# An attention pair loop written out on VectorE, ScalarE and GpSimd, with waits for constant counts carried by the instructions

## The chip, the cores and the metric

The kernel runs on one core of one Trainium2 chip. The metric is the time of one execution on the device in microseconds (us); lower is better. The core's engines run streams of instructions of their own: TensorE (PE in the rows, its weight loads PEld), VectorE (DVE), ScalarE (ACT), GpSimd (POOL) and SyncE (SP, which issues the DMAs here). They meet only through semaphores. A name with a q behind it (DVEq) is that engine's sequencer, which reads the stream and handles waits, register operations and branches itself.

## The reference

Eight images and eight texts go through one early-fusion transformer layer in fp32. Tokens are made from image patches and joined with 128 text tokens each (192 tokens per sample, 12 tiles of 128). Then come attention with 16 heads, and a feed-forward layer with a dense part and a part that picks experts by product keys:

```python
h = _L0_tok_ref(x, ...)                      # layernorm, 768 -> 256, layernorm
h = jnp.concatenate([h, txt], axis=1)        # (8, 192, 256)
h = h + attn(_layernorm(h))                  # 16 heads of 64, 2 null keys, alibi, causal
h = h + ffn(_layernorm(h))
# attn: q = l2norm(xn @ Wq) * q_scale; k likewise; out = softmax(8 q k^T + slope * bias) v; out @ Wout
# ffn:  dense = silu(h @ W_up.T) @ W_down.T
#       top-8 of 64 keys on two axes, top-8 of their 64 sums, w = silu(h . down_embed[i] * softmax), sum w * up_embed[i]
```

## The kernel before

There are three stages. A prologue of some 60 us loads the weights, makes the tokens and starts the first attention units. The attention runs over 32 units: 4 groups of 2 samples each, times 8 pairs of heads. The code calls a unit a pair and numbers it k = 8 g + m, with the group g and the pair of heads m. The feed-forward stage then runs over the 12 tiles, one step each; its first work is already threaded into the last four pairs (k = 28 to 31, the code's tile 0 to 3).

The order of the work is written out by hand for each engine. Each engine has its own list for a pair, and the pairs overlap: while TensorE finishes pair k, the scores of k + 2 and the projections of k + 4 are under way.

- TensorE (`pair` under `block.tensor`): projections of k + 4 (L1258), transposes of the first half of the probabilities (L1289), values of k + 1 (L1268), transposes of the second half, transposes of queries and keys (L1314), scores of k + 2 in two halves (L1279), probabilities times values in two halves (L1302). The second half of the scores waits for `a_pT`, the copy of the second half of the transposed probabilities out of PSUM. TensorE's 32 pairs are written out in Python and wait for constant counts.
- VectorE: `row_min` (L634, scores plus bias and the row's minimum), `divide` of the first half (L647, L652), `qk_scale` (L625), `probs_copy` (L642), `divide` and `probs_copy` of the second half, `qk_norms` (L619).
- GpSimd: `inv_norms` (L357, L359), `pair_bias` of the first head (L374), `null_keys` (L364), `pair_bias` of the second head (L374), `null_values` (L370); with m = 7 `operand_v` ahead of these (L448, L450).
- ScalarE: the exponentials (L953), copies out of PSUM, squares.

On VectorE, ScalarE and GpSimd groups 0 to 2 are one loop of the hardware with three iterations of 8 pairs (L832, L1126, L463). Counts that they wait for there depend on the loop's register. Group 3 is written out with constant counts on all engines. The feed-forward stage has the steps -1, 0 and 9 to 12 written out and 1 to 8 in a loop of two steps.

VectorE and GpSimd wait in many places through a helper, which makes the wait an instruction of its own that also counts up a semaphore nobody reads:

```python
        def wait_alone(engine, semaphore, value, name):

            engine.wait_ge(semaphore, value)
            engine.sem_inc(passed[name])
```

A plain `wait_ge` for a constant, with no such increment behind it, is put by the compiler on the next instruction, as far as that has room for it.

## Time and profile before

| | |
|---|---|
| median of 3 runs | 610.59 us (609.38 to 611.42) |
| the profiled execution, its own time | 610.77 us |
| its span, first to last instruction | 608.7 us |
| mean granted TensorE clock, as a share of full speed | 0.983 |
| TensorE busy | 574.3 us, 94% of the span |
| VectorE busy | 533.6 us, 88% |
| ScalarE busy | 457.0 us, 75% |
| GpSimd busy | 438.2 us, 72% |

The span is what the profile's views cover; the execution's own time is 2.1 us longer. Line numbers are those of the kernel before.

### The profile page before, as it was taken

The numbers are of one execution on the slowest core, as the hardware profiler recorded it, in microseconds if no ns is written. First come the engines' busy times: TensorE is split into PE (matmuls) and PEld (weight loads), VectorE is DVE, ScalarE is ACT, GpSimd is POOL, SyncE is SP. The second block draws the span as 40 slices with busy tenths as digits, with TensorE's granted clock in tenths as the row PEclk, the third lists the DMA queues.
The fourth block names the chain that finished last, engine by engine and source line by source line (L and its number), as shares of the span: only waits on it lengthen the run. The fifth ranks groups of instructions, "written<-read, shape, count | busy, mean of one in ns | idle before, by whom it ended". The sixth has DMA issues, their size and how long they took to land.

```text
span 608.7 us, 14366 instructions
## 1 busy us (share of the span) xinstructions
PE 574.3 (94%) x4273; PEld 472.7 (78%) x4273; DVE 533.6 (88%) x1733; ACT 457.0 (75%) x1376; POOL 438.2 (72%) x510
## 2 busy tenths in 40 slices
PE   4898999999999999999998699999999999999978
PEld 3787899988998888998865467777777777777766
DVE  4977899989998999999879889999999999999873
ACT  2787999888897988988773766866866866866932
POOL 6667567766677666776617388798798788789871
PEclk9998999999999999999997989999999999999999
DMA  8930000000000000000002100100100101000000
GB/s 271 365 145 0 3 2 2 3 3 1 2 2 3 2 2 2 2 1 4 1 2 69 36 13 23 36 20 15 34 25 10 34 30 64 0 9 10 0 10 17
DMA packets 14462, 19.35 MB, mean 32 GB/s; under 512 B 1458, under 2 KB 12226, under 8 KB 13636
## 3 DMA queue, kind: packets, MB, share of 16 engines
q1 hardware_dynamic: 14404, 18.64, 9.1%
q8 instruction: 29, 0.48, 0.3%
q14 instruction: 29, 0.24, 0.1%
HBM read 12.87 MB, written 1.57 MB: 24 GB/s over the span
## 4 chain that ended last, share of the span: by engine, by line
PE 79%; DVE 8%; ACT 4%; POOL 3%; issue 3%; DMA 1%; SPq 0%; DVEq 0%; ACTq 0%; POOLq 0%
PE psum L1258 13%; PE psum L1460 7%; PE psum L1330 6%; PE psum L1486 6%; PE psum L1279 6%; PE psum L1480 6%; PE psum L1302 5%; PE psum L1268 5%; PE psum L1349 5%; PE psum L1289 5%; PE psum L1343 4%; PE psum L1314 3%; PE psum L1467 3%; PE psum L1214 2%; PE psum L1474 2%
## 5 line engine op out<-in xcount | busy, mean ns | idle before, releaser
L473 POOL TENSOR_TENSOR pxy<-epx 128x1024 f32<-128x1024 f32 x48 | 90.5, 1905 | 0.2 <-ACT epx L993 0.2
L374 POOL TENSOR_TENSOR pbias<-dist,slope 96x292 f32<-96x292 f32 x64 | 69.5, 1087 | 21.9 <-POOL kT L364 9.6
L487 POOL TENSOR_TENSOR wh<-wh 128x1024 f32<-128x1024 f32 x34 | 80.3, 2363 | 6.4 <-DVE wh L855 5.5
L359 POOL TENSOR_TENSOR rn<-rn,half 128x12 f32<-128x12 f32 x32 | 73.4, 2293 | 2.7
L855 DVE SCALAR_TENSOR_TENSOR wh<-psum,gsil 128x1024 f32<-128x1024 f32 x48 | 58.2, 1216 | 12.1 <-PE psum L1467 5.1
L1258 PE MATMUL psum<-Wq_sb,xnT_all 128*128 128x128 f32 x384 | 62.1, 285 | 1.4 <-ACT xnT_all L1071 1.1
L953 ACT ACTIVATE up_sb<-up_sb,rowmin 96x98 f32<-96x98 f32 (+1 forms) x128 | 51.7, 406 | 13.1 <-DVE rowmin L634 13.1
L1258 PE MATMUL psum<-Wkv_sb,aT_all 128*128 128x128 f32 x384 | 59.0, 277 | 0.0
L953 ACT ACTIVATE S<-S,rowmin 96x98 f32<-96x98 f32 (+1 forms) x128 | 51.7, 407 | 8.3 <-DVE rowmin L634 8.2
L1258 PEld LDWEIGHTS psum<-Wq_sb,xnT_all 128*128 128x128 f32 x384 | 51.1, 194 | 5.2 <-issue 1.7
L840 DVE TENSOR_TENSOR pxy<-psum,pxy 128x2048 f32<-128x2048 f32 x24 | 53.7, 2279 | 0.0
L1137 ACT ACTIVATE gsil<-pxy,rz 128x1024 f32<-128x1024 f32 x48 | 51.4, 1144 | 1.2 <-DVE pxy L840 1.2
L1460 PEld LDWEIGHTS psum<-fT,Wup_sb 128*128 128x128 f32 x384 | 47.0, 200 | 6.0 <-issue 5.0
L1258 PEld LDWEIGHTS psum<-Wkv_sb,aT_all 128*128 128x128 f32 x384 | 51.0, 193 | 0.0
L1268 PE MATMUL psum<-Wkv_sb,aTv 128*128 128x128 f32 x384 | 49.0, 277 | 0.6 <-ACT xnT_all L1071 0.6
L1460 PE MATMUL psum<-fT,Wup_sb 128*128 128x128 f32 x384 | 47.2, 284 | 0.6 <-ACT oT L1037 0.6
L1268 PEld LDWEIGHTS psum<-Wkv_sb,aTv 128*128 128x128 f32 x384 | 45.4, 192 | 0.8 <-issue 0.8
L357 POOL TENSOR_SCALAR rn<-ss 128x12 f32<-128x12 f32 x32 | 8.0, 250 | 52.1 <-DVE ss L619 50.4
L1480 PE MATMUL psum<-Wdn_sb,act 128*128 128x256 f32 x192 | 45.0, 385 | 0.5 <-ACT act L1132 0.5
L1349 PE MATMUL psum<-down_sb,fT 128*128 128x512 f32 x96 | 43.2, 592 | 0.0
L1279 PE MATMUL psum<-kT,qT 64*96 64x98 f32 (+1 forms) x512 | 42.5, 301 | 0.0
L1480 PEld LDWEIGHTS psum<-Wdn_sb,act 128*128 128x128 f32 x192 | 36.8, 193 | 6.9 <-ACT act L1132 0.6
(164 smaller groups left out, 1565.9 us busy)
## 6 DMA issues: line engine op xcount, KB each, us to landing
oTs<-oT SPq DMA_DIRECT2D x8, 512.0 KB, 3.5
Wkv_sb<-Wkv SPq DMA_DIRECT2D x2, 1024.0 KB, 11.7
oT<-patches SPq DMA_DIRECT2D x4, 384.0 KB, 6.0
out<-hid SPq DMA_DIRECT2D x12, 128.0 KB, 1.7
Wq_sb<-Wq SPq DMA_DIRECT2D x1, 1024.0 KB, 8.7
Wout_sb<-Wout SPq DMA_DIRECT2D x1, 1024.0 KB, 13.5
Wup_sb<-WupT SPq DMA_DIRECT2D x1, 1024.0 KB, 15.0
down_sb<-downT SPq DMA_DIRECT2D x1, 1024.0 KB, 16.2
```

Of the source, the lines that this page charges most:

```text
L359: nc.gpsimd.tensor_tensor(rn[:], rn[:], half[:, 0:4 * TPG], ALU.pow).then_inc(a_rn, 1)
L374: nc.gpsimd.tensor_tensor(pbias[:, hh, :], dist[:], slope[:, bass.ds(m * 2 + hh, 1)].broadcast_to([QB, SC]), ALU.mult).then_inc(a_bias, 1)
L473: nc.gpsimd.tensor_tensor(pxy[:, h], e[:, h * EX:(h + 1) * EX].unsqueeze(2).broadcast_to([P, EX, NKEY]), e[:, RH * EX + h * NKEY:RH * EX + ...
L487: nc.gpsimd.tensor_tensor(wh[:, into, :], wh[:, into, :], wh[:, other, :], ALU.add).then_inc(f_sum, 1)
L855: nc.vector.scalar_tensor_tensor(out=wh[:, h, :], in0=psum[:, at * 512:at * 512 + EXPERTS], scalar=0.0, in1=gsil[:, h].rearrange("p x y -> ...
L953: nc.scalar.activation(S[s][:, b, hh, lo:lo + cnt], S[s][:, b, hh, lo:lo + cnt], ACT.Exp, bias=rowmin[:, b, hh, q:q + 1], scale=-1.0, accu ...
L1258: last = mm(bank[t // 2][:, ((t % 2) * 2 + j) * P:((t % 2) * 2 + j + 1) * P], lhs[:, c, g * TOK + t * P:g * TOK + (t + 1) * P], w[:, c, m ...
L1268: last = mm(bank[2][:, t * P:(t + 1) * P], aTv[:, c, t * P:(t + 1) * P], Wkv_sb[:, c, m * P + INNER:(m + 1) * P + INNER], start=(c == 0), ...
L1279: last = mm(bank[3 + 2 * b + hh][0:QB, at:at + cnt], qT[lo:lo + DH, s, b * N + q * QB:b * N + (q + 1) * QB], kT[lo:lo + DH, s, b, 0:cnt], ...
L1349: last = mm(bank[2 + k][:], fT[:, slot, c, :], down_sb[:, c, k * 512:(k + 1) * 512], start=(c == 0), stop=(c == DC - 1))
L1460: last = mm(bank[4 + k][:, j * P:(j + 1) * P], Wup_sb[:, c, f * P:(f + 1) * P], fT[:, slot, c, :], start=(c == 0), stop=(c == DC - 1))
L1480: mm(bank[home][:, 0:DIM], act[:, slot, k, :], Wdn_sb[:, k, :], start=(k == 0), stop=False)
```

## The change

The three hardware loops over groups 0 to 2 become Python loops, so that all 32 pairs stand written out on every engine, with constant counts. The helper leaves out its increment where the count is a constant; the wait then goes to the instruction behind it. In the feed-forward loop, whose counts are registers' values, the helper does what it did. TensorE's and SyncE's streams are the same as before.

```diff
@@ -213,7 +213,8 @@
         def wait_alone(engine, semaphore, value, name):
 
             engine.wait_ge(semaphore, value)
-            engine.sem_inc(passed[name])
+            if not isinstance(value, int):
+                engine.sem_inc(passed[name])
 
@@ -460,7 +461,7 @@
-            with pool.Fori(0, GROUPS - 1) as g:
+            for g in range(GROUPS - 1):
                 group(g * PAIRS, g, False)
             group((GROUPS - 1) * PAIRS, GROUPS - 1, True)
             negatives(0)
@@ -829,7 +830,7 @@
-            with dve.Fori(0, GROUPS - 1) as g:
+            for g in range(GROUPS - 1):
                 group(g, False)
             group(GROUPS - 1, True)
             dve.wait_ge(a_oT, GROUPS * PAIRS + 1)
@@ -1123,7 +1124,7 @@
-            with ac.Fori(0, GROUPS - 1) as g:
+            for g in range(GROUPS - 1):
                 group(g, False)
             group(GROUPS - 1, True)
```

First place: GpSimd, one pair inside the loop before. The rows on L215 and L358 are register operations that work out a count to wait for; `rn` are the inverse norms, `pbias` the bias, `kT` and `V` take the null keys and values. The increments of the helper are not printed.

```order
L357 TENSOR_SCALAR rn<-ss 128x12 [waits a_ss]
L358 ISA
L359 TENSOR_TENSOR rn<-rn,half 128x12 [waits a_rn]
L215 REGISTER_ALU
L215 ISA [waits a_rn]
L374 TENSOR_TENSOR pbias<-dist,slope 96x292 [waits a_min]
L364 COPY kT<-nullkT 128x2 x2
L215 REGISTER_ALU [waits a_nk]
L374 TENSOR_TENSOR pbias<-dist,slope 96x292 [waits a_min]
L370 COPY V<-nullv 2x128 [waits a_oT]
L370 COPY V<-nullv 2x128
```

The same engine and pair after the change, whose lines are one further down:

```order
L358 TENSOR_SCALAR rn<-ss 128x12 [waits a_ss,a_nv]
L360 TENSOR_TENSOR rn<-rn,half 128x12 [waits a_rn]
L375 TENSOR_TENSOR pbias<-dist,slope 96x292 [waits a_min,a_rn]
L365 COPY kT<-nullkT 128x2 x2
L375 TENSOR_TENSOR pbias<-dist,slope 96x292 [waits a_min,a_nk]
L371 COPY V<-nullv 2x128 [waits a_oT]
L371 COPY V<-nullv 2x128
```

The work and its order are the same. The register operations are gone, and the waits for GpSimd's own results (`a_rn`, `a_nk`) stand with the instruction behind them, no longer ahead of it.

Second place: VectorE, before, where the loop over groups ends and the written-out group begins (in the first two iterations the branch goes back from here to the loop's start):

```order
L642 COPY up_sb<-psum 98x576 [waits a_trp]
L618 REGISTER_ALU
L619 TENSOR_REDUCE ss<-sq 128x12 [waits a_sq]
L832 REGISTER_ALU
L832 COMPARE_AND_BRANCH
L634 ISA up_sb,rowmin<-psum,pbias 96x98 [waits a_bias,a_sc]
```

After the change the same place, and every other passage from a group to the next, reads so:

```order
L643 COPY up_sb<-psum 98x576 [waits a_trp]
L620 TENSOR_REDUCE ss<-sq 128x12 [waits a_sq]
L635 ISA up_sb,rowmin<-psum,pbias 96x98 [waits a_sc,a_bias]
```

The branch and the register operations are gone. VectorE's stream as a whole grows from 831 to 1248 such rows, GpSimd's from 335 to 403.

## Rows read from the trace of the kernel before

**Rows 1.** The page: the span, busy time by engine, and TensorE's granted clock in tenths

```profile
span 608.7 us, 14366 instructions
...
PE 574.3 (94%) x4273; PEld 472.7 (78%) x4273; DVE 533.6 (88%) x1733; ACT 457.0 (75%) x1376; POOL 438.2 (72%) x510
...
PEclk9998999999999999999997989999999999999999
```

**Rows 2.** Stretches: from:to, length, busy time of each engine, clock, DMA

```profile
74.41:258.85 184.44, 183.16 (x1895) 165.03 (x1893) 165.85 (x661) 163.97 (x573) 128.99 (x182) 1.00 0.01 2
250.51:258.85 8.34, 8.34 (x89) 7.50 (x87) 7.60 (x31) 7.46 (x26) 5.67 (x8) 1.00 0.01 3
158.37:166.58 8.21, 8.21 (x89) 7.50 (x87) 7.47 (x31) 7.40 (x26) 6.05 (x8) 1.00 0.00 1
124.29:133.37 9.08, 8.42 (x88) 7.51 (x86) 7.16 (x31) 6.74 (x25) 5.84 (x8) 1.00 0.00 1
191.58:200.64 9.06, 8.43 (x88) 7.52 (x87) 7.17 (x31) 6.75 (x25) 5.81 (x8) 1.00 0.01 3
258.85:291.91 33.06, 33.06 (x346) 30.00 (x344) 30.11 (x121) 29.83 (x104) 22.96 (x32) 1.00 0.01 2
291.91:332.56 40.65, 36.36 (x269) 27.75 (x268) 33.61 (x138) 25.25 (x99) 19.71 (x30) 0.94 0.05 14
466.64:489.32 22.68, 22.65 (x116) 17.02 (x115) 21.66 (x58) 16.33 (x41) 19.38 (x16) 1.00 0.07 23
```

**Rows 3.** The weight loads of the scores: start, duration, idle time before and its releaser

```profile
258.17 0.42 PEld L1279 LDWEIGHTS psum<-kT,qT 64*96 64x96 f32 x8 [0.21 <-DVE up_sb L642]
...
165.40 0.93 PEld L1279 LDWEIGHTS psum<-kT,qT 64*96 64x96 f32 x16 [0.17 <-issue]
```

**Rows 4.** Timeline of VectorE, second divide in a loop pair and a written-out pair

```profile
256.00 1.46 DVE L652 TENSOR_SCALAR S<-S,rrec 96x98 f32<-96x98 f32 x4
...
272.60 1.39 DVE L652 TENSOR_SCALAR S<-S,rrec 96x98 f32<-96x98 f32 x4
```

**Rows 5.** Timeline of GpSimd in the same two pairs, and its next inverse norms

```profile
255.34 0.30 POOL L364 COPY kT<-nullkT 128x2 f32<-128x2 f32 x2
255.99 0.67 POOL L374 TENSOR_TENSOR pbias<-dist,slope 96x292 f32<-96x292 f32 x1 [0.34 <-POOL kT L364]
...
271.94 0.30 POOL L364 COPY kT<-nullkT 128x2 f32<-128x2 f32 x2
272.52 0.67 POOL L374 TENSOR_TENSOR pbias<-dist,slope 96x292 f32<-96x292 f32 x1 [0.28 <-POOL kT L364]
...
275.71 0.25 POOL L357 TENSOR_SCALAR rn<-ss 128x12 f32<-128x12 f32 x1 [1.83 <-DVE ss L619]
276.04 2.29 POOL L359 TENSOR_TENSOR rn<-rn,half 128x12 f32<-128x12 f32 x1
```

**Rows 6.** Timeline of VectorE and TensorE where the loop begins its second iteration

```profile
123.48 0.94 DVE L619 TENSOR_REDUCE ss<-sq 128x12 f32<-128x768 f32 x1
125.86 0.26 DVE L634 CUSTOM_DVE_ANT_0 up_sb<-psum,pbias 96x98 f32<-96x98 f32 x1 [1.45 <-issue]
...
130.89 0.70 PE L1289 MATMUL psum<-ident,S 96*98 96x96 f32 x6 [0.66 <-DVE pTs L642]
```

**Rows 7.** Loop instructions of the sequencers there: ns min/median/max, first to last start

```profile
L832 DVEq COMPARE_BRANCH  x1: 68/68/68, 122.6 to 122.6; - x1
L832 DVEq FUSED_REGOPS  x1: 92/92/92, 125.5 to 125.5; - x1
...
L1126 ACTq COMPARE_BRANCH  x1: 45/45/45, 127.1 to 127.1; - x1
L1126 ACTq FUSED_REGOPS  x1: 68/68/68, 127.3 to 127.3; - x1
```

**Rows 8.** Timeline of VectorE, the first feed-forward statistics inside pair 28

```profile
296.81 0.42 DVE L658 TENSOR_TENSOR hid<-hid,psum 128x256 f32<-128x256 f32 x1 [0.55 <-PE psum L1330]
297.38 0.43 DVE L662 BATCH_NORM_STATS2 fst<-hid 128x6 f32<-128x256 f32 x1
```

## The prediction

> **What bounds the kernel now.** I read the page first. TensorE is busy in 94% of the span, ahead of VectorE with 88%, and its granted clock is full except in two short places [rows 1]. Whatever the change saves on the other engines therefore counts only where TensorE waits for them. So the next view is the table of stretches, cut at the start of each pair's first product of probabilities and values on TensorE (L1302), which gives the length of a pair [rows 2].
>
> It has five kinds of stretch. The 22 intervals from pair 1 to pair 23, all in the hardware loops, take 184.44 us. A plain one takes 8.34 us; there are 17 like it, 8.33 us on the mean. The interval that ends at m = 4 takes 8.21 us, three times. Where the loop goes from one iteration to the next, twice, it takes 9.08 and 9.06 us. Check: 17 x 8.33 + 3 x 8.21 + 9.08 + 9.06 = 184.4. The last group, which is written out already but still has the helper's increments, needs 33.06 us for 4 pairs of the same work, 8.27 each. A feed-forward step takes 22.68 us with TensorE busy for 22.65 of them: nothing that is saved elsewhere can shorten steps 1 to 8, and their stream is not changed anyway.
>
> Why is a loop pair longer than 8.21? TensorE's own view shows one place: the second half of the scores waits 0.21 us for the copy of the transposed probabilities by VectorE, and in the 8.21 us pair its 16 weight loads follow each other without that wait [rows 3]. I take 8.21 as the length of a pair in which TensorE waits for nobody. What makes VectorE late is the second divide, four small instructions that take 1.46 us in the loop pair and 1.39 us in the written-out one [rows 4]. Beside it GpSimd makes the second bias, from 255.99 to 256.66 and from 272.52 to 273.19 [rows 5]; the divide begins with or just behind it and is stretched until the bias is through. So the bias's start decides. It stands behind the two copies of the null keys, with 0.34 us of idle time in the loop and 0.28 us written out [rows 5]. These 0.06 us less are the 0.07 us that the divide loses and the 0.06 us by which the pair is shorter. This is a chain of cause that I can carry on.
>
> **The change part by part.**
>
> *Waits carried, and no register operations, in a plain pair.* GpSimd's bias has its own `a_nk` to wait for, which now stands on the instruction. What that costs is to be seen at the inverse norms: L357 ends at 275.96, and L359, which carries its wait for L357, starts at 276.04, a gap of 0.08 us [rows 5]. The second bias then comes 0.34 - 0.08 = 0.26 us earlier than in the loop and 0.20 us earlier than in the last group. TensorE's remaining wait is 8.34 - 8.21 = 0.13 us in the loop and 8.27 - 8.21 = 0.06 us in the last group, both less than that. So it goes entirely, and TensorE is late next: pairs of 8.21. I do not count a gain below 8.21, since no row has one. The same gap in front of the first bias gives nothing that I count: TensorE doesn't wait behind it.
>
> *The loop's end.* At the branch VectorE's sequencer takes the jump at 122.6 and handles the next instruction, at the loop's start, at 125.5, 2.8 us later; ScalarE's goes on after 0.2 us [rows 7]. VectorE had work queued, so that 1.45 us of it are seen as idle time between L619 and the first row minimum, with nothing that the profile shows to wait for [rows 6]. TensorE pays with 0.66 us of idle time ahead of L1289 [rows 6] and a pair of 9.08 instead of 8.34. With the branch gone the next instruction is simply the next in the stream. Both passages become plain pairs.
>
> The Trainium skill, page "Runtime: NRT & Kernel Launch", section "Instruction fetch mechanics", says that instructions are fetched ahead in sequence only, that a taken branch to a target outside the two blocks held must fetch first and stalls, and that going on over a block's edge is mostly hidden. VectorE's row agrees with the first; that ScalarE's branch took 0.2 us fits a target that was still held, which no row can show. By that page a straight stream saves the two stalls, as the rows do.
>
> The sum for pairs 1 to 23: 184.44 - 22 x 8.21 = 184.44 - 180.62 = **3.82 us**. Of it 18.14 - 2 x 8.21 = 1.72 are the two passages and 2.10 the plain pairs. For pairs 24 to 27: 33.06 - 4 x 8.21 = **0.22 us**.
>
> *Pairs 28 to 31 and the first step.* Here TensorE is busy for 36.36 of 40.65 us [rows 2], so that 4.3 us are waits in which the others' chains count. The helper's waits for VectorE's own results cost 297.38 - 297.23 = 0.15 us each [rows 8], GpSimd's 0.28; carried, I take 0.08 for either from [rows 5]. By the code there are 14 of them in this stretch (statistics, mean, norm, candidates, ranks). About half can lie on the path, at some 0.1 us each: **0.7 us**. The bounds are 0, if all lie beside other work, and 1.4.
>
> *Prologue and steps -1, 0 and 9 to 12.* The same kind of gap, a dozen times on chains that only partly end in a wait of TensorE: in the steps TensorE is nearly always busy. I take **0.4 us**, bounds 0 and 0.8.
>
> *What it adds.* Nothing is computed more. VectorE, ScalarE and GpSimd read a longer stream instead of repeating one. I put that at nothing, because the last group is such a stream on all four engines and its four pairs, at 8.27, are the even ones [rows 2]. Uncovered, a hole would cost what the passages do, 0.75 us of TensorE's time each.
>
> Together 3.82 + 0.22 + 0.7 + 0.4 = 5.1 us. The span goes from 608.7 to 603.6, the execution from 610.77 to 605.6. The median before lies 0.2 below the profiled execution, so the forecast is **605.4 us**.
>
> **The rivals.**
>
> *Pairs stay at the last group's length.* If the bias's start is not what decides, or another wait ends 0.06 us later (the copy must also wait for TensorE's transposes), the pairs come to 8.27: 184.44 - 22 x 8.27 = 2.5 us, nothing for pairs 24 to 27, and little of the small terms. For it speaks that 8.27 is measured for written-out code and 8.21 only for one pair in eight. Against it, the step from 0.34 to 0.28 moved the pair by just as much. It gives 610.6 - 2.5 = 608.1, or 607.5 with some of the rest. Chance 0.2.
>
> *Only the passages count.* TensorE is busy for 8.34 of 8.34 us in a plain pair [rows 2]; if that is its own pace, the waits of the others are hidden and only 9.08 + 9.06 - 2 x 8.34 = 1.5 us go: 609.1 us, no change that can be told. Against it is the 0.21 us wait in [rows 3]. Chance 0.08.
>
> *The longer stream starves VectorE.* The hole of 2.8 us at the branch shows that fetching can be exposed on this engine. If the straight stream ran dry as well wherever VectorE needs a new piece of it, each hole would cost TensorE 0.75 us. To be slower by 0.3% (1.8 us) they must eat the 5.1 us first: (5.1 + 1.8) / 0.75 = 9 holes. With ten the time is 605.4 + 7.5 = 612.9. Against it: none in the written-out group, on which VectorE's instructions are as many per pair. Chance 0.04.
>
> *The clock.* In the stretch from 291.91 on the granted clock is 0.94 on the mean [rows 2], that is 12% of it at the lower of the two levels (1.2 GHz in place of 2.4), after TensorE had stood idle. That costs up to 0.12 x 40.65 / 2 = 2.4 us. Other idle times there can take that away or double it: 603.0 or 607.8. I leave it in the range. The chance that it decides is 0.08.
>
> **How the numbers follow.** The forecast has 0.6: all of its pairs at 8.21 and some of the small terms. With least and most of these it reaches from 610.6 - 4.0 = 606.6 to 610.6 - 6.2 = 604.4, and the runs before lie within 1 us on either side of their median. With the rival at 607.5 to 608.1 and the clock at 603.0, 603.3 to 608.2 holds 8 in 10. A measurement of this kernel tells 0.3%, 1.8 us, from no change. Faster than 608.8 are the forecast, the first rival and nearly all of the clock's: 0.88. Within 0.3%: the passages alone and a rest, 0.09. Slower: 0.03.
>
> **What would show it.** In the profile after: no idle time of 1.45 us on VectorE ahead of a row minimum between groups, and pairs 8 to 9 and 16 to 17 as long as the others; GpSimd's second bias within 0.1 us behind the null keys; no wait of TensorE's scores for L642; pairs of 8.21; steps of 22.68 unchanged. It is wrong if the gap in front of the bias shrinks and the pair stays at 8.27 or above, if VectorE shows idle time put down to issue in the middle of a group, or if the stretch behind pair 27 grows.

## The result, and the profile after

The changed kernel takes 602.7 us (median of 4 runs, 600.45 to 603.1), the kernel before beside it 610.95 us (4 runs, 609.38 to 611.42). The ratio is 0.9862, with a 95% interval of 0.9831 to 0.9892: 8.25 us less, where 5.1 were forecast. The forecast's range ended at 603.3 and missed the time by 0.6 us. The side was right, the size was not. A miss of 0.6 us is within chance: two later medians of the same kernel, 603.8 and 603.26, lie on either side of that bound.

The profiled execution of the changed kernel took 600.45 us, the shortest of its four, and so overstates the gain. Its page answers to [rows 1]:

```profile
span 598.7 us, 13626 instructions
...
PE 567.9 (95%) x4273; PEld 472.4 (79%) x4273; DVE 525.2 (88%) x1733; ACT 457.5 (76%) x1376; POOL 443.5 (74%) x510
...
PEclk9999999999999999999997789999999999999999
```

740 instructions are gone (14366 to 13626), none of them counted as busy. VectorE is busy for 8.4 us less with the same 1733 instructions, and TensorE for 6.4 us less with the same 4273: it is their durations that went down, TensorE's in part by its clock, as the end of this section shows.

The stretches, cut at the same product as [rows 2] (now L1303; every line number has moved by one): from:to, length, busy time of TensorE, its weight loads, VectorE, ScalarE and GpSimd, granted clock, DMA share and GB/s.

```profile
70.08:250.48 180.40, 180.40 (x1895) 166.81 (x1893) 159.50 (x664) 164.49 (x573) 133.50 (x182) 1.00 0.01 2
242.28:250.48 8.20, 8.20 (x89) 7.58 (x87) 7.22 (x33) 7.46 (x27) 5.96 (x8) 1.00 0.01 2
250.48:283.28 32.80, 32.80 (x347) 30.33 (x345) 28.89 (x123) 29.88 (x105) 23.60 (x32) 1.00 0.01 2
457.94:480.62 22.68, 22.65 (x115) 17.01 (x114) 21.66 (x57) 16.34 (x41) 19.38 (x16) 1.00 0.08 23
```

Pairs 1 to 23 went from 184.44 to 180.40 us and pairs 24 to 27 from 33.06 to 32.80. Every one of these 26 intervals is 8.20 us now, those between groups too; 22 x 8.20 = 180.4. A feed-forward step is unchanged at 22.68.

The chain inside a pair, in the timeline of GpSimd, VectorE and the weight loads (start, duration, line, operation, idle time before it and its releaser), answers to [rows 3 to 5]:

```profile
255.07 0.30 POOL L365 COPY kT<-nullkT 128x2 f32<-128x2 f32 x2
255.45 0.67 POOL L375 TENSOR_TENSOR pbias<-dist,slope 96x292 f32<-96x292 f32 x1
255.97 1.06 DVE L653 TENSOR_SCALAR up_sb<-up_sb,rrec 96x98 f32<-96x98 f32 x4
...
257.51 0.92 PEld L1280 LDWEIGHTS psum<-kT,qT 64*96 64x96 f32 x16 [0.17 <-issue]
```

The second bias stands 0.08 us behind the copies (255.37 to 255.45) instead of 0.34 behind them, and starts 0.52 us ahead of the divide instead of with it. The divide takes 1.06 us where it took 1.46, and the 16 weight loads of the scores follow each other without the 0.21 us wait.

Where the first group ends, VectorE has no hole; this answers to [rows 6]:

```profile
118.23 0.94 DVE L620 TENSOR_REDUCE ss<-sq 128x12 f32<-128x768 f32 x1
119.09 0.25 DVE L635 CUSTOM_DVE_ANT_0 up_sb<-psum,pbias 96x98 f32<-96x98 f32 x1
```

From the first such product of pair 0 to that of pair 31, the kernel before needs 261.05 us and the changed one 255.97: 5.08 us less. It is made of 0.24 for pair 0, 4.04 for pairs 1 to 23, 0.26 for 24 to 27 and 0.53 for 28 to 31. This is nearly the whole sum of the forecast, with nothing yet behind pair 31. The remainder was there:

```profile
580.40:601.66 21.26, 17.96 (x107) 14.82 (x106) 14.09 (x15) 9.14 (x15) 12.18 (x6) 0.92 0.02 7
590.59:594.00 3.41, 3.41 (x13) 2.66 (x12) 0.00 (x0) 1.82 (x3) 0.00 (x0) 0.50 0.00 0
```

These are the last step of the kernel before (from the step's first residual sum on VectorE to the next such sum) and a stretch within it at the lower clock, 1.2 GHz. In the changed kernel the same step is

```profile
572.06:591.65 19.59, 16.29 (x107) 13.62 (x106) 14.09 (x14) 9.15 (x15) 12.20 (x6) 1.00 0.02 8
582.03:585.44 3.41, 3.41 (x20) 2.65 (x20) 1.08 (x2) 2.29 (x4) 0.00 (x0) 1.00 0.00 0
```

1.67 us shorter, with the same 107 products in it, and 20 instead of 13 of them in 3.41 us behind the wait. Both kernels wait there equally long, as TensorE's timeline shows, first of before, then of after:

```profile
586.73 1.67 PE L1480 MATMUL psum<-Wdn_sb,act 128*128 128x256 f32 x7
590.36 1.79 PE L1474 MATMUL psum<-ident,wh 128*128 128x128 f32 x8 [1.96 <-POOL wh L487]
```

```profile
578.82 1.24 PE L1481 MATMUL psum<-Wdn_sb,act 128*128 128x256 f32 x5
582.03 1.09 PE L1475 MATMUL psum<-ident,wh 128*128 128x128 f32 x8 [1.96 <-POOL wh L488]
```

TensorE stands idle for 1.96 us in both. Before, the clock fell 0.23 us behind that idle time; after, it did not. That is a difference which no instruction of the change explains.

The same happens a second time, ahead of pair 0, whose first product starts at 65.89 before and at 61.80 after. TensorE's timeline and the stretch up to that product, of before and then of after:

```profile
54.85 1.51 PE L1222 MATMUL psum<-ident,oT 128*128 128x128 f32 x6 [1.92 <-DVE oT L585]
...
54.85:65.89 11.04, 10.29 (x82) 9.50 (x82) 8.41 (x32) 7.98 (x27) 6.03 (x8) 0.85 0.01 1
```

```profile
52.32 0.85 PE L1223 MATMUL psum<-ident,oT 128*128 128x128 f32 x6 [1.93 <-DVE oT L586]
...
52.32:61.80 9.48, 8.72 (x83) 7.93 (x83) 7.86 (x32) 7.88 (x27) 6.05 (x8) 1.00 0.00 0
```

At the end of an idle time of the same length the clock of the kernel before falls, at 54.70, for 3.41 us, and it needs 1.56 us more; after, the clock stays up. The other 2.5 us of the 4.09 lie ahead of this place, and no run shows their cause. Nor is this the change's: of all the profiles the four without the early low stretch begin pair 0 at 61.80 to 62.03 us, and the sixteen with it at 63.69 to 66.69, kernels with the old and the changed prologue among both.

Around the first feed-forward step the sign is the other one. Each kernel has two low stretches from pair 31 on, of 6.8 and 6.8 us before and of 6.8 and 10.2 us after. From pair 31 to the beginning of the last step the changed kernel needs 0.84 us more, so that of the 1.67 us only 0.83 are left in all that follows pair 31.

### The profile page after: what moved, and what is told of

The parts are those of the page before. It is cut to its first block, busy times and chain, and to the rows that moved or that the text cites. A ratio compares the mean times of both kernels' runs of the same rounds, so it can differ in the third digit from the quotient of the medians.

```text
span 598.7 us, 13626 instructions
## 1 busy us (share of the span) xinstructions
PE 567.9 (95%) x4273; PEld 472.4 (79%) x4273; DVE 525.2 (88%) x1733; ACT 457.5 (76%) x1376; POOL 443.5 (74%) x510
## 4 chain that ended last, share of the span: by engine, by line
PE 86%; DVE 6%; POOL 4%; ACT 2%; issue 1%; DMA 0%; DVEq 0%; POOLq 0%; ACTq 0%
PE psum L1259 14%; PE psum L1461 7%; PE psum L1269 7%; PE psum L1487 6%; PE psum L1331 6%; PE psum L1481 6%; PE psum L1303 6%; PE psum L1280 6%; PE psum L1350 6%; PE psum L1290 5%; PE psum L1344 4%; PE psum L1315 3%; PE psum L1468 3%; PE psum L1475 2%; PE psum L1215 2%; POOL wh L488 1%
## 5 line engine op out<-in xcount | busy, mean ns | idle before, releaser
L375 POOL TENSOR_TENSOR pbias<-dist,slope 96x292 f32<-96x292 f32 x64 | 75.9, 1187 | 7.7 <-DVE rowmin L635 3.0
L358 POOL TENSOR_SCALAR rn<-ss 128x12 f32<-128x12 f32 x32 | 8.0, 251 | 55.6 <-DVE ss L620 54.0
L1487 PE MATMUL psum<-up_sb,wT 128*128 128x256 f32 x176 | 41.1, 384 | 0.0
## 6 DMA issues: line engine op xcount, KB each, us to landing
Wkv_sb<-Wkv SPq DMA_DIRECT2D x2, 1024.0 KB, 10.2
```

The costliest lines, as they stand in the source:

```text
L375: nc.gpsimd.tensor_tensor(pbias[:, hh, :], dist[:], slope[:, bass.ds(m * 2 + hh, 1)].broadcast_to([QB, SC]), ALU.mult).then_inc(a_bias, 1)
L1487: last = mm(bank[home][:, 0:DIM], lhs[:, e, :], up_sb[:, e, :], start=False, stop=(e == EC - 1))
```

## The experiments

Theory of the pairs: three causes, the passages, the register arithmetic and the helper's increments, as the forecast has them. Theory of the rest: the last step's clock. The rival to both was a saving elsewhere, outside the pairs.

**The parts of the change, on one chip.** The kernel before beside these four: 610.0 us, 17 runs.

The changed kernel itself, once more.

> The changed kernel once more, beside the kernel before. The pairs were 8.20 us in its profile, which with the two passages gives 4.5 us; the measured gain was 8.25. Theory A (the rest is real: the carried waits also shorten the prologue and the tail, together by some 3 us): again 7.5 to 9 us faster, and every execution's span at least 7 us shorter. Theory B (the rest is how the granted clock and the first loads fell in a few executions): between 4.5 and 7 us faster, with spans of one kernel that lie 1 to 3 us apart and go with the clock.

603.8 us (602.4 to 605.36), ratio 0.9898 (0.987 to 0.9926), 6.2 us less, as theory B has it. Pairs of 8.20, last step 19.59 at the full clock. Pair 0 began at 66.69 this time and the profiled execution took 605.36. Of the 10.0 us between the first two profiles 4.1 thus lay ahead of pair 0, which is chance, and 5.9 behind its start.

Only the loops written out, the increments kept:

```
-            with pool.Fori(0, GROUPS - 1) as g:
+            for g in range(GROUPS - 1):
...
-            with dve.Fori(0, GROUPS - 1) as g:
+            for g in range(GROUPS - 1):
...
-            with ac.Fori(0, GROUPS - 1) as g:
+            for g in range(GROUPS - 1):
```

> All pairs written out, the helper's increments kept everywhere, so that every wait of the helper stays an instruction of its own. Pairs as in the last group before, 8.27 us, and no passage of 9.07: 184.44 - 22 x 8.27 = 2.5 us less, 3 with the first pair. If the bias's start is what decides, GpSimd's gap ahead of the second bias is 0.28 and TensorE's scores still wait for L642 by 0.06. Rival (the register operations on VectorE were the cost): pairs of 8.20 already here, 4.5 us less. Theory A and B both give no more than the pairs.

603.84 us (600.49 to 605.24), ratio 0.9892 (0.9859 to 0.9924), no passages, and every pair 8.27:

```profile
253.06 0.30 POOL L364 COPY kT<-nullkT 128x2 f32<-128x2 f32 x2
253.64 0.67 POOL L374 TENSOR_TENSOR pbias<-dist,slope 96x292 f32<-96x292 f32 x1 [0.28 <-POOL kT L364]
253.72 1.40 DVE L652 TENSOR_SCALAR S<-S,rrec 96x98 f32<-96x98 f32 x4
255.83 0.42 PEld L1279 LDWEIGHTS psum<-kT,qT 64*96 64x96 f32 x8 [0.15 <-DVE up_sb L642]
```

This is the last group's pair of [rows 4, 5], now everywhere: the gap of 0.28, the divide of 1.40, and a wait of TensorE that is smaller but still there. The rival, pairs of 8.20, is refuted. The time is 6.2 us below the kernel before, though, where 3 were expected. Its last step was 19.60 us at the full clock as well. 26 pairs at 0.07 us more should still make it 1.8 us slower than the changed kernel, and it is not. The profile shows where they came back, in the interval from pair 30 to pair 31. First the changed kernel's second divide there and GpSimd's products beside it, then this kernel's:

```profile
311.29 4.25 DVE L653 TENSOR_SCALAR up_sb<-up_sb,rrec 96x98 f32<-96x98 f32 x4
...
311.46 3.78 POOL L474 TENSOR_TENSOR pxy<-epx 128x1024 f32<-128x1024 f32 x2
```

```profile
318.25 2.59 DVE L652 TENSOR_SCALAR up_sb<-up_sb,rrec 96x98 f32<-96x98 f32 x4
...
318.82 3.78 POOL L473 TENSOR_TENSOR pxy<-epx 128x1024 f32<-128x1024 f32 x2
```

The four small divides, 0.91 us when nothing is beside them, take 4.25 us where GpSimd's two products begin 0.17 us behind their start, and 2.59 where they begin 0.57 us behind it. One by one, the divides that are slow end just behind a product: in the changed kernel the second and third end at 313.48 and 315.31, the products at 313.37 and 315.24, while in this kernel three divides were through when the first product began, and only the fourth was held up, to 320.84 behind a product's end at 320.73. TensorE waits for them with the last pair's transposes: the interval was 8.96 us in place of 10.61.

Only the increments dropped, the loops kept (in the loops the counts are register values, so there the program stays as it was):

```
             engine.wait_ge(semaphore, value)
-            engine.sem_inc(passed[name])
+            if not isinstance(value, int):
+                engine.sem_inc(passed[name])
```

> The three loops kept, the increments left out where the count is a constant (prologue, last group, written-out feed-forward steps). Loop pairs stay at 8.33 and the passages at 9.07; pairs 24 to 27 come to 8.20, 0.3 us less. Theory A: prologue and tail bring some 3 us more, so about 3.5 us faster. Theory B: they bring less than 1 us, so at most 1.3 us faster.

610.1 us (604.45 to 611.89, 12 runs), ratio 0.999 (0.9963 to 1.0017): no change that can be told. Within this one kernel the profile shows both kinds of pair side by side, the last of the loop and the first written out:

```profile
251.49:259.83 8.34, 8.34 (x88) 7.50 (x86) 7.60 (x31) 7.47 (x26) 5.67 (x8) 1.00 0.01 3
259.83:268.03 8.20, 8.20 (x88) 7.58 (x86) 7.46 (x32) 7.38 (x26) 6.05 (x8) 1.00 0.01 2
```

One pair in eight was not as expected: those that end at m = 4 took 8.38 us in place of 8.21, with GpSimd idle for 0.64 us ahead of the first bias where the kernel before has 0.34, and no run shows why. Its pairs 28 to 31 were shorter by 0.6 us too, but its last step was 21.21 us at a clock that fell at 591.44.

The increments dropped inside the pairs' part of the program, kept in the prologue and the feed-forward steps:

```
+        in_pairs = [False]
...
-            if not isinstance(value, int):
+            if not isinstance(value, int) or not in_pairs[0]:
```

> The changed kernel with the increments kept outside the 32 pairs, that is in the prologue and in the written-out feed-forward steps. Pairs of 8.20 and no passages, as in the changed kernel. Theory A: some 3 us slower than the changed kernel on the same chip. Theory B: within 1 us of it.

601.98 us (601.62 to 606.23), ratio 0.9887 (0.9854 to 0.9921), pairs of 8.20, last step 19.61. The changed kernel's 0.9898 is not below it, which refutes theory A's 3 us, but intervals of 2 us to either side can't tell 0.4. For the steps the rows can: from pair 31 to the last residual sum this profile needs 277.58 us and that of after_control below, with low stretches of the same lengths, 277.51. So the steps gain next to nothing by their dropped increments. For the prologue, whose length varies by itself, it stays open.

**Is the length itself the matter?** Theory: where the last step's idle time comes in time decides whether the clock falls behind it. I lengthened pair 10 by repeating its projections into the same bank. The kernel before beside these: 609.36 us, 28 runs.

```
+                    if k == 10:
+                        for _ in range(2):
+                            for t in range(2):
+                                for j, (lhs, w) in enumerate(((xnT_all, Wq_sb), (aT_all, Wkv_sb))):
+                                    for c in range(DC):
+                                        mm(bank[0][:, (t * 2 + j) * P:(t * 2 + j + 1) * P],
...
```

> The changed kernel with 16 projections of pair 14 computed a second time on TensorE in pair 10, 1.8 us of useless work in the stage where TensorE is never waited for by less. Theory B1 (the tail's clock depends on where its idle times fall in time, and execution begins at much the same place against it): the tail falls to the lower level as in the kernel before, from 19.6 back to 21.3 us, and the time grows by 1.8 + 1.7 = 3.5 us over the changed kernel. Theory B2 (where an execution begins is by chance, the tail has the lower level now and then in any kernel): it grows by 1.8 us in the median.

607.26 us (605.88 to 608.54), ratio 0.9956 (0.9941 to 0.9971). The name is wrong: the 16 products cost 3.57 us, 0.22 each (the pair took 11.77), not 1.8. Last step 19.58, where theory B1 had 21.3 for 1.8 us. At twice that delay, and with no changed kernel beside it on this chip, it decides nothing between the two.

The same with range(4):

> The same with 32 projections, 3.6 us. Theory B1: this moves the tail by about as much as its stretch of the lower clock lasts in the profile (3.4 us), so that it falls as in the changed kernel again: 3.6 us over the changed kernel, hardly more than the delay of 1.8. Theory B2: also 3.6 us, but with a delay of 1.8 at half of it.

611.54 us (610.91 to 612.39), ratio 1.0025 (1.0009 to 1.0041); really 7.15 us of delay, last step 19.58, which decides nothing either.

The kernel before with range(2):

> The kernel before with the same 1.8 us of useless projections in pair 10. Theory B1: its tail leaves the lower level, 19.6 us in place of 21.3, and the useless work costs nothing: same time as the kernel before within 0.5 us. Theory B2: 1.8 us slower than the kernel before.

613.73 us (610.7 to 616.5), ratio 1.0065 (1.0042 to 1.0088), 3.57 us of delay, last step 21.23 with the clock low at 590.88. Inconclusive for the same reason: a delay of half that size was wanted. The kernel before itself stood otherwise on this chip: 20 of its 28 executions had a mean granted clock of 0.986 (median 609.1 us) and 8 one of 0.983 (612.1), where on the chip of the first four runs 15 of 17 had 0.983.

The changed kernel with one increment back, that behind the wait for the null keys ahead of the second bias:

```
-            if not isinstance(value, int):
+            if not isinstance(value, int) or semaphore is a_nk:
                 engine.sem_inc(passed[name])
```

> The changed kernel in which one wait alone keeps its increment, GpSimd's for the null keys, ahead of the second bias. If that bias's start sets the pair, the gap ahead of it goes from 0.08 to about 0.2 and a pair stays between 8.20 and 8.27; by my chain of cause 0.12 of the 0.20 us go, so some 8.20 to 8.22 with no more than 0.4 us in all. Rival (the register operations and VectorE's own waits were what mattered): exactly 8.20.

603.99 us (602.3 to 605.42), ratio 0.9914 (0.9891 to 0.9937), and pairs of 8.20:

```profile
247.52 0.67 POOL L375 TENSOR_TENSOR pbias<-dist,slope 96x292 f32<-96x292 f32 x1 [0.18 <-POOL kT L365]
247.94 1.06 DVE L653 TENSOR_SCALAR S<-S,rrec 96x98 f32<-96x98 f32 x4
```

The gap is 0.18 us with the increment, and the bias still starts 0.42 us ahead of the divide. In pair 10 of this profile the divide still takes 1.29 us and the pair is 8.20 all the same. So this gap alone, on which the forecast put the pair's gain, doesn't make it. The first bias also starts sooner behind the inverse norms (0.08 us in place of 0.34), and the two together bring the second one forward. One thing more is in this profile: its last step took 21.03 us with the clock low at 583.83, though it is a changed kernel.

**The clock of the last step.** Four kernels on one chip, the kernel before beside them at 610.67 us (29 runs).

The kernel before, with TensorE kept busy in the idle time of the last step:

```
                 down(slot, range(FC // 2))
+                for _ in range(7):
+                    mm(bank[4][:, 0:P], Wup_sb[:, 0, 0:P], ident[:], start=True, stop=True)
                 pe.wait_ge(f_sum, 3 * t)
```

> The kernel before, with 7 more products of 128 columns on TensorE, into a bank that nobody reads, put where the last step's output waits for the statistics (the idle 1.96 us at 588.40 to 590.36). In the kernel before the granted clock goes to its lower level at 590.59, just behind this idle time, and the last step takes 21.26 us. Theory A (the idle time ahead of the last outputs takes the clock down, and the change's remaining 1.7 us are that this does not happen in the changed kernel): no low stretch behind 580, a last step of 19.6 us, the pairs unchanged at 8.33, and a time 1.7 us below the kernel before, some 608.5. Theory B (the last step is shorter because the changed kernel's waits there are shorter, whatever the clock does): last step 21.2, no change of the time.

608.76 us (608.11 to 610.56, 12 runs), ratio 0.9987 (0.9964 to 1.001). The median moved by 1.9 us, where 1.7 were expected, but the interval reaches over 1, since some executions of the kernel before came out at 605 to 607. The profile leaves no doubt about the step:

```profile
587.66 1.72 PE L1506 MATMUL psum<-ident,Wup_sb 128*128 128x128 f32 x14
589.81 1.09 PE L1474 MATMUL psum<-ident,wh 128*128 128x128 f32 x8 [0.42 <-POOL wh L487]
```

```profile
579.83:599.44 19.61, 17.85 (x121) 15.34 (x120) 14.09 (x15) 9.15 (x15) 12.22 (x6) 1.00 0.02 8
```

The first fence is the timeline of TensorE, the second the last step. Work was added, and the step is 1.65 us shorter: the idle time is 0.42 us instead of 1.96 and the clock stays up.

The changed kernel with 8 projections repeated, range(1), 1.78 us:

> The changed kernel, with the projections of one pair (the eleventh) done once more: 8 products of 0.223 us each, 1.78 us more work in the middle of the kernel, so that the last step begins 1.8 us later. Theory A1 (whether the clock falls in the last step depends on when its idle time comes): in the shift of 1.8 us the idle time falls where a low stretch follows; last step 21.2, low stretch behind 580, and 1.8 + 1.7 = 3.5 us more than the changed kernel, some 607. Theory A2 (the changed kernel's last step keeps the full clock wherever it comes): last step 19.6, and 1.8 us more, some 605.5.

606.29 us (601.25 to 607.48, 12 runs), ratio 0.9932 (0.9904 to 0.996): 3.0 us more than the changed kernel on this chip, for 1.8 us of work, where theory A1 has 3.5.

```profile
576.59:597.86 21.27, 17.97 (x107) 14.72 (x106) 14.09 (x14) 9.14 (x15) 12.20 (x6) 0.92 0.02 7
586.97:590.38 3.41, 3.41 (x13) 2.48 (x12) 0.00 (x0) 2.16 (x4) 0.00 (x0) 0.50 0.00 0
```

The kernel before with the same:

> The kernel before, with the same 1.78 us of projections more. Theory A1 (place in time): the last step's idle time leaves the place where the clock falls behind it, last step 19.6 and nearly no change of the time, 610.0 to 610.5. Theory A2 (the kernel before falls always): last step 21.2 and 1.8 us more, some 612.

610.93 us (607.92 to 612.32, 12 runs), ratio 1.0002 (0.9978 to 1.0026): 0.3 us more for the same work, again as theory A1 has it.

```profile
583.01:602.58 19.57, 16.27 (x107) 13.62 (x106) 14.08 (x14) 9.14 (x15) 12.19 (x6) 1.00 0.02 8
```

Each kernel has taken the other's last step. The changed kernel now has the low stretch and the kernel before has lost it, with the same edit far ahead of the step, while the idle time ahead of it stayed at 1.96 to 1.97 us. So it isn't the length of the step's waits that decides; a shift in time does. This rests on one profile of each kernel, with medians that go the same way but whose intervals overlap. Nor is it the time counted from the program's first instruction: in two profiles whose clock fell the idle time ended at 586.25 and 586.56 us, in three whose clock stayed up at 586.78, 586.80 and 586.89. Against what the place in time counts, these runs leave open.

The changed kernel beside them:

> The changed kernel itself once more, beside the three others on the same chip. Pairs of 8.20 and a last step of 19.6 us with no low stretch behind 580; 6 to 8 us below the kernel before, 602 to 604. If its last step comes out at 21.2 in the profile, the clock there is a matter of each execution and not of the kernel.

603.26 us (600.26 to 605.0, 6 runs), ratio 0.9892 (0.9851 to 0.9933), last step 19.58 at the full clock. Single executions differ all the same, and with the clock: the three with a mean of 0.983 took 604.04 to 605.0 us, the three with 0.986 took 600.26 to 602.48.

**Which loop does what, and a kernel that is kept busy.** The kernel before beside these: 609.9 us, 23 runs.

The changed kernel with VectorE's loop kept:

```
-            for g in range(GROUPS - 1):
+            with dve.Fori(0, GROUPS - 1) as g:
                 group(g, False)
```

> The changed kernel with VectorE's loop over the groups kept (and with it the increments of its waits inside it); GpSimd and ScalarE written out. The forecast's mechanism (VectorE's branch makes the long passages, GpSimd's late bias the long plain pairs): two passages of 9.0 us, plain pairs of 8.20 to 8.27, 1.7 to 2.5 us more than the changed kernel. Rival (any loop does it): passages as here, and plain pairs of 8.33 too, 4 us more.

606.52 us (605.01 to 608.35, 12 runs), ratio 0.9946 (0.9928 to 0.9965). Plain pairs 8.20; the passages are there, and longer than before:

```profile
122.08:131.72 9.64, 8.40 (x88) 7.60 (x86) 7.43 (x31) 7.22 (x27) 5.91 (x8) 1.00 0.01 2
189.12:198.67 9.55, 8.41 (x89) 7.60 (x87) 7.44 (x31) 7.23 (x27) 5.91 (x8) 1.00 0.01 3
```

```profile
123.82 0.26 DVE L635 CUSTOM_DVE_ANT_0 up_sb<-psum,pbias 96x98 f32<-96x98 f32 x1 [1.84 <-issue]
...
129.26 0.71 PE L1290 MATMUL psum<-ident,S 96*98 96x96 f32 x6 [1.24 <-DVE pTs L643]
```

VectorE's hole alone makes the passage: 1.84 us idle there, 1.24 on TensorE. A passage costs 9.6 - 8.2 = 1.4 us in this kernel and 0.75 in the kernel before. Its last step had the low stretch (at 586.37, 21.26 us), which is in its time too: 2.9 us more than the changed kernel with its last step kept busy, below, on the same chip, of which the pairs are 2.8.

The changed kernel with GpSimd's loop kept:

```
-            for g in range(GROUPS - 1):
+            with pool.Fori(0, GROUPS - 1) as g:
                 group(g * PAIRS, g, False)
```

> The changed kernel with GpSimd's loop over the groups kept (and with it the increments of its waits inside it); VectorE and ScalarE written out. The forecast's mechanism (the second bias stands too late, behind GpSimd's two waits in a row, 0.34 us in the loop): no long passage, plain pairs of 8.27 to 8.33, 1.5 to 3 us more than the changed kernel. Rival (the length of a plain pair is VectorE's doing): pairs of 8.20, no change.

607.89 us (605.23 to 609.01, 12 runs), ratio 0.9974 (0.9951 to 0.9997). No passage, all pairs of the loop 8.34:

```profile
253.11 0.67 POOL L375 TENSOR_TENSOR pbias<-dist,slope 96x292 f32<-96x292 f32 x1 [0.34 <-POOL kT L365]
253.13 1.46 DVE L653 TENSOR_SCALAR S<-S,rrec 96x98 f32<-96x98 f32 x4
255.30 0.42 PEld L1280 LDWEIGHTS psum<-kT,qT 64*96 64x96 f32 x8 [0.22 <-DVE up_sb L643]
```

GpSimd alone brings back all of the plain pair's lengthening, row by row as in [rows 3 to 5], although VectorE's code is the changed one. By the pairs each loop kept costs about 3 us, 2 x 1.4 for VectorE's and 0.24 + 22 x 0.14 for GpSimd's, and both together only 4.3: the two causes overlap, as the passage of 9.08 and the pair of 8.21 at m = 4, which gpsimd_loop_kept lacks, show. Its median lies 4.3 us above that of after_tail_busy, 1 us more than its pairs explain; the profiled execution was the fastest of the 12, and what the others spent more no profile shows. ScalarE's loop was not kept alone, so no run shows its own share.

The changed kernel with TensorE busy in the last step, as in before_tail_busy:

> The changed kernel with the 7 products into an unread bank in the last step's idle time, as in before_tail_busy. Its last step had the full clock in three of four profiles of the changed kernel's kind, so little is left to win: last step 19.6 us in every profile, the median 0 to 0.5 us below the changed kernel's 603.3. If the changed kernel's own last step keeps its clock in every execution: no difference.

603.58 us (601.1 to 604.78), ratio 0.9909 (0.9878 to 0.9939), last step 19.6. No difference to the changed kernel, which had no low stretch there in any of its three profiles.

The changed kernel kept busy in four idle times. Besides the 7 products above:

```
+                if tile == 3:
+                    for _ in range(7):
+                        mm(bank[4][:, 0:P], Wup_sb[:, 0, 0:P], ident[:], start=True, stop=True)
                 pe.wait_ge(a_pT, 2 * k + 1)
...
+                if c and not d:
+                    pe.wait_ge(f_act, 2)
+                    for _ in range(10):
+                        mm(bank[4][:, 0:P], Wup_sb[:, 0, 0:P], ident[:], start=True, stop=True)
                 if c:
                     pe.wait_ge(f_wh, 4 * t + 2)
...
+                if c and not d:
+                    for _ in range(14):
+                        mm(bank[4][:, 0:P], Wup_sb[:, 0, 0:P], ident[:], start=True, stop=True)
                 if a:
                     f_T(t + 2)
```

> The changed kernel with such products, whose results nobody reads, in four idle times of TensorE: 7 ahead of the last pair's second transposes (1.88 us idle), 10 and 14 in the first step of the feed-forward part (2.49 and 3.45 us), 7 in the last step (1.97 us). Theory A (idle time takes the clock down some us later, and the lower level then costs half of TensorE's busy time in it): the low stretches of 6.8 and 10.2 us behind 317.5 and 338 go, TensorE was busy for 6.2 and 6.8 us in them, and up to half of that, 6.5 us, is won, less what was waiting for others anyway: 3 to 6 us below the changed kernel, 597 to 600. Theory C (the low level there has another cause, such as the heavy work ahead of it): low stretches as before, and the kernel 0 to 2 us longer than the changed one.

599.93 us (596.5 to 600.35), ratio 0.9822 (0.9786 to 0.9858), faster than either kernel, and 3.6 us below after_tail_busy on the same chip. These are the two low stretches of the changed kernel that are gone,

```profile
317.51:324.30 6.79, 6.19 (x36) 5.34 (x35) 6.67 (x9) 1.76 (x2) 5.19 (x4) 0.50 0.40 141
337.99:348.19 10.20, 6.81 (x17) 3.98 (x18) 9.09 (x13) 2.89 (x5) 9.79 (x10) 0.50 0.00 1
```

and this is the same part of the kernel kept busy, at the full clock throughout:

```profile
320.50:350.00 29.50, 26.41 (x181) 20.91 (x181) 28.66 (x66) 18.02 (x43) 20.19 (x17) 1.00 0.17 55
```

Last, both kernels kept busy in these four places on one chip; the kernel before beside them 610.72 us, 11 runs.

> The kernel before with the same products in the same four idle times as after_busy. Theory A (the clock behind idle time is a cost of its own, which the change only moved by chance in the last step): no low stretch but the early one, last step 19.6 us, pairs still 8.33 with two passages of 9.1; 1.7 us from the last step and some 3.4 us from the first step and the last pair less than the kernel before: 605 to 606. Rival (the added products delay the kernel before, whose waits are longer): less than 3 us won, 607 or more.

605.5 us (601.81 to 606.29), ratio 0.9911 (0.9886 to 0.9936). The 38 added products take 5.2 us off the kernel before.

> after_busy once more, beside before_busy. With the clock the same in both, the difference is that of the pairs alone: 4.5 us for the pairs up to 27 and 0.5 for pairs 28 to 31, 5.0 us below before_busy, near the 5.1 us of the forecast. Rival (the change saves more than that outside the pairs, in ways that the clock only covered): 6.5 us or more below before_busy.

599.74 us (596.39 to 600.91), ratio 0.9823 (0.9797 to 0.9849). The difference to before_busy is 5.8 us. The stretches from pair 0 to pair 31 and from there to the last residual sum, first of before_busy, then of after_busy_again:

```profile
64.81:326.07 261.26, 257.99 (x2576) 227.91 (x2574) 231.96 (x941) 225.79 (x801) 173.72 (x249) 1.00 0.01 2
326.07:600.33 274.26, 268.38 (x1411) 204.50 (x1410) 253.09 (x641) 188.27 (x462) 221.65 (x167) 1.00 0.08 25
```

```profile
62.00:317.86 255.86, 254.36 (x2577) 230.10 (x2575) 223.82 (x941) 225.80 (x801) 178.46 (x249) 1.00 0.01 2
317.86:592.05 274.19, 268.33 (x1411) 204.51 (x1410) 253.20 (x640) 188.21 (x462) 221.25 (x167) 1.00 0.08 25
```

With the clock alike, the change is worth 5.40 us up to pair 31 and 0.07 in all that follows: 5.5 us. The rest of the 5.8 lies within the spread of either median.

## Why the prediction was right and where it was wrong

*Pairs 1 to 23.* Forecast 3.82 us, measured 4.04: the pair came to 8.20, the value read off the pair that ends at m = 4 [rows 2]. The passages went, as forecast, and vector_loop_kept shows that VectorE's loop makes them by itself. The trace agrees with what the Trainium skill, page "Runtime: NRT & Kernel Launch", section "Instruction fetch mechanics", says of a straight stream being mostly hidden: from pair 0 to pair 27 of the changed kernel VectorE has 0.2 us of idle time in all put down to issue, where one passage had 1.45. The rival of a starved VectorE is refuted, and so is that of the passages alone.

*The mechanism of the plain pair.* Right in its chain: bias, divide, copy, scores. gpsimd_loop_kept and loops_out_only show the chain at three sizes, the divide at 1.46, 1.40 and 1.06 us beside pairs of 8.34, 8.27 and 8.20. Too narrow in one point: the forecast counted the gap ahead of the first bias at nothing. With that gap closed, the second could stay at 0.18 us and the divide at up to 1.29 us, and the pair still was 8.20 (null_keys_wait_alone).

*Pair 0.* Not counted; 0.24 us, since its interval is a loop pair too.

*Pairs 24 to 27.* 0.22 forecast, 0.26 measured. *Pairs 28 to 31 and the first step:* 0.7 forecast, 0.53 measured up to pair 31 and 0.75 over the forecast's whole stretch (40.65 us before; 283.28 to 323.18, 39.90 us, after). The gap inside it went from 0.15 to 0.04 us (288.59 to 288.63), answering to [rows 8], where 0.08 was taken. The rival in which pairs stay at 8.27 is refuted.

*Prologue and steps -1, 0 and 9 to 12.* **This is the term that failed.** It stood at 0.4 us with bounds of 0 and 0.8, for waits alone. Of waits, the steps hold nothing that can be told: with the clock alike all that follows pair 31 gains 0.07 us, and pairs_only agrees. What it should have held is the clock behind TensorE's idle times: 1.67 us less in the last step, 0.84 more around the first step, and 1.56 less in the prologue of the first profile. The row was there to be read: a low stretch of 3.41 us right behind an idle 1.96 us. The forecast did name the clock, but as a rival for the stretch from 291.91 on alone, with a chance of 0.08. That its 603.0 us lies near the measured 602.7 is luck: there the clock went the other way. A time 5 us earlier can change what the clock does behind any idle time of TensorE, wherever in the kernel it is.

*The sum.* From pair 0 to pair 31 the three profiles of the changed kernel are 5.1 to 5.2 us shorter, and behind pair 31 0.8, 0.9 and 1.5 us, the clock's share, together 5.9 to 6.7. By medians the changed kernel gained 8.25 us in its first comparison and 6.2 and 7.4 in the two later ones, whose intervals (0.987 to 0.9926, 0.9851 to 0.9933) hold this sum; the first (0.9831 to 0.9892, that is 6.6 to 10.3) barely reaches it. What is missing there lies, in the profile, ahead of pair 0, with 1.56 us of clock and 2.5 of unknown cause; whether it does so in the other three executions no trace shows. The forecast of 5.1 was the worth of the instructions, which came out at 5.1 to 5.5; the time also held the clock's share and the prologue's chance. What stays open, too, is why GpSimd's products in pair 31 begin 0.4 us later behind the divide in one kernel, and why single executions of one kernel are up to 5 us apart; in part they go with their mean granted clock.

## What to carry to other kernels

Read the granted clock behind every idle time of the bounding engine, and when a change shifts the time, give each of these stretches its own term with both signs. To tell what instructions are worth, compare two kernels that are both kept busy there; to win it for good, put work whose results nobody reads into the idle time (here 3.6 us on top of the change). A loop on an engine that is not the bound can cost at its passage, by a hole in its stream, and in each iteration, by register arithmetic ahead of a small instruction; keeping one loop at a time shows which, as it did here for VectorE and GpSimd.

## What the runs showed of the hardware

- The granted clock of TensorE fell to 1.2 GHz behind an idle 1.96 us in some executions' last step and stayed at 2.4 in others, with the same instructions in the step, and likewise behind an idle 1.93 us in the prologue. A shift of 1.78 us turned it over in the last step of both kernels, in one profile of each. Filling the idle time down to 0.42 us kept it up.
- With TensorE kept busy in four places, 17 us at the lower level were gone from the changed kernel's middle part, and 3.6 us of its time. TensorE was busy for 6.2 and 6.8 us in them, half of which, 6.5 us, is the most that the clock could give back.
- A taken branch at the end of VectorE's loop went with 1.45 and 1.84 us of idle time there in two kernels, and with pairs longer by 0.75 and 1.4 us. Where the same loop ends and goes on into the last group, with no branch back, the pair was 8.27 and 8.20 us, like the ones behind it.
- VectorE's four divides of 96x98 took 1.06, 1.40 and 1.46 us, as GpSimd's bias began 0.52, 0.08 and 0.01 us ahead of them, and 2.59 or 4.25 us beside two products of 1.9 us each. The divides that were held up ended 0.1 us behind the end of GpSimd's instruction; with GpSimd's start 0.57 us behind the first divide only one of four was held up, with 0.17 us two, and the four took 1.7 us longer. Whether GpSimd's products could be held back until the divides are through wasn't tried.
